# A macaron block (mixture of experts, attention, mixture of experts): down products in float32 with other rings, chunks and store queue

### What is the reference?

```python
# x: (16, 512, 256) float32
def moe(t):                      # 16 experts, each token goes to 4 of them
    tidx, tw = route(t)          # sigmoid scores, 2 of 4 groups, top 4, weights scaled by 2.5
    h  = silu(t @ gate_w[e].T) * (t @ up_w[e].T)      # 128 wide, for every expert e
    yo = h @ down_w[e].T                              # back to 256
    shared = (silu(t @ sh_gate_w.T) * (t @ sh_up_w.T)) @ sh_down_w.T   # 256 wide
    return sum(tw[k] * yo[tidx[k]] for k in range(4)) + shared

def attention(t):                # linear attention over each sequence of 512 tokens, 16 heads of 16
    q = softplus(gelu(t @ q_w1.T + q_b1) @ q_w2.T + q_b2)
    k = softplus(gelu(t @ k_w1.T + k_b1) @ k_w2.T + k_b2)
    v = gelu(t @ v_w.T + v_b);  g = gelu(t @ g_w.T + g_b)
    z = 1 / (q . k.sum(tokens) * scale + 256)
    return ((q (k^T v) * scale + v) * z * g) @ p_w.T + p_b

x = x + 0.5 * moe(layernorm(x))
x = x + attention(layernorm(x))
x = x + 0.5 * moe(layernorm(x))
```

### What was edited?

- The down weights are held once in float32 (`dn`), and the down product is one float32 product per block and weight, not three float16 ones. `h_hi` and `h_lo` fall away; one ring `h` of three float32 buffers takes the place of `sp_g`, `h_hi` and `h_lo`.
- `ybuf` has eight buffers instead of four; the ring of x has three instead of four.
- Each expert layer runs in three chunks of 5, 6 and 5 sequences instead of four of 3, 5, 5 and 3. That makes 56 + 64 + 56 = 176 tiles a layer instead of 40 + 56 + 56 + 40 = 192, or 32 tiles (16 pairs) fewer in all.
- The 16 blocks of zeros behind the experts' rows are issued in four pieces of four, which the plan places singly.
- The store of y is issued from ScalarE's queue, which reads the rows' addresses from the table itself.
- The plan counts 1.3 us for each switch of ScalarE's function table; `softplus` is two pieces, `exp` and `ln`, and `ot` is one piece per half.

```diff
 SLOT = 256
 ROW = 2 * D
-CHUNKS = (3, 5, 5, 3)
+CHUNKS = (5, 6, 5)
 NC = len(CHUNKS)
-RING_X = 4
+RING_X = 3
 RING_W = 8
 RING_S = 3
 RING_F = 1
 LATE, FILL = 1.5, 1.2
 RING_P = 3
-RING_Y = 4
+RING_Y = 8
+RING_H = 3
 GATES, DOWNS, SIDES = 2, 1, 4
+SWITCH = 1.3
...
-        SP=dict(wload=0.5, load=0.5, store=0.5, zero_rows=1.0, tails=24.0, xload=2.6, ystore=0.5),
+        SP=dict(wload=0.5, load=0.5, store=0.5, zero_rows=1.0, tails=6.0, xload=2.6),
-                 silu=0.62, h_hi=0.63, yev=0.62, xta_hi=1.2, gelu=2.0, absolute=1.05, softplus=5.5, gate_gelu=1.9, ot=3.6),
+                 silu=0.62, yev=0.62, xta_hi=1.2, gelu=2.0, absolute=1.05, exp=2.1, ln=2.1, gate_gelu=1.9, ot=1.6, ystore=0.7),
-    MOVES = dict(wload=0.8, load=1.6, store=1.6, zero_rows=14.0, tails=24.0, xload=2.9, ystore=0.85, scatter=1.7, gather=1.7)
+    MOVES = dict(wload=0.8, load=1.6, store=1.6, zero_rows=14.0, tails=6.0, xload=2.9, ystore=0.85, scatter=1.7, gather=1.7)
+    TABLE = dict(sigmoid=("exp", "gelu", "silu"), silu=("silu",), gelu=("gelu",), gate_gelu=("gelu",), exp=("exp",), ln=("ln",))
...
-            piece("tails", q, ("table_cols", q), ("zero_rows", 0))
+            for e in range(0, E, 4):
+                piece("tails", (q, e), ("table_cols", q), ("zero_rows", 0), *[("next", "tails", (q, e - 4))] * (e > 0))
...
-        piece("softplus", n, ("absolute", (n, 0)), ("absolute", (n, 1)))
+        piece("exp", n, ("absolute", (n, 0)), ("absolute", (n, 1)))
+        piece("ln", n, ("exp", n))
...
-        freed = self.h_freed_by.get(g - 3)
-        piece("silu", g, ("gate", g), *[("h_lo", g - 2)] * (g > 1))
+        freed = self.h_freed_by.get(g - RING_H)
+        piece("silu", g, ("gate", g), *[freed] * (g >= RING_H))
         piece("up", g, ("gate", g), *[("prod", g - 1)] * (g > 0))
         piece("prod", g, ("up", g), ("silu", g))
-        piece("h_hi", g, ("prod", g), *[freed] * (g > 2))
-        piece("h_lo", g, ("h_hi", g))
         piece("gate", g + 1, ("up", g), *[("silu", g + 1 - GATES)] * (g + 1 >= GATES))
...
+        if name in self.TABLE and self.table not in self.TABLE[name]:
+            at += SWITCH
...
+        if name in self.TABLE and self.table not in self.TABLE[name]:
+            self.table = self.TABLE[name][0]
...
-        dn_hi = sb("dn_hi", [P, NE, D], F16)
-        dn_lo = sb("dn_lo", [P, NE, D], F16)
+        dn = sb("dn", [P, NE, D])
...
-        sp_g = sb("sp_g", [P, 2, TOK])
-        h_hi = sb("h_hi", [P, 3, TOK], F16)
-        h_lo = sb("h_lo", [P, 3, TOK], F16)
+        h = sb("h", [P, RING_H, TOK])
...
-            def tails(q):
-
-                sp.wait_ge(ends_done, q + 1)
-                if q == 0:
-                    sp.wait_ge(zeros_stored, 16)
-                for e in range(0, E, 4):
-                    _, rows4 = nc.values_load_multi_w_load_instructions(
-                        ends[0:1, q, e:e + 4], engines=[mybir.EngineType.SP], min_val=0, max_val=E * stage[q]["region"] - SLOT,
-                        skip_runtime_bounds_check_because="an expert's rows end within its region, a tile before the next one's")
-                    for row in rows4:
-                        sp.dma_start(xd[q % NC][bass.ds(row, SLOT), :], zeros[:, :]).then_inc(tails_filled, 16)
-
-            row_of = {}
+            def tails(key):
+
+                q, e = key
+                if e == 0:
+                    sp.wait_ge(ends_done, q + 1)
+                    if q == 0:
+                        sp.wait_ge(zeros_stored, 16)
+                _, rows4 = nc.values_load_multi_w_load_instructions(
+                    ends[0:1, q, e:e + 4], engines=[mybir.EngineType.SP], min_val=0, max_val=E * stage[q]["region"] - SLOT,
+                    skip_runtime_bounds_check_because="an expert's rows end within its region, a tile before the next one's")
+                for row in rows4:
+                    sp.dma_start(xd[q % NC][bass.ds(row, SLOT), :], zeros[:, :]).then_inc(tails_filled, 16)
...
-                    row_of[2 * p + a] = found[a]
...
-            def ystore(t):
-                q = plan.stage_of_tile(t)
-                sp.wait_ge(yev_done, t + 1)
-                sp.dma_start(yd[q % NC][bass.ds(row_of.pop(t), SLOT), :].rearrange("(j p) c -> p j c", j=2),
-                             ybuf[:, t % RING_Y].bitcast(U32)).then_inc(y_stored[t % RING_Y], 16)
...
-                pe.wait_ge(hi_done, g + 1)
-                pe.wait_ge(lo_done, g + 1)
+                pe.wait_ge(prod_done, g + 1)
...
-                        w_hi, w_lo = (w[:, bass.ds(e, 1), :].rearrange("p e o -> p (e o)") for w in (dn_hi, dn_lo))
-                        pe.matmul(dst, h_hi[:, g % 3, c], w_hi, start=True, stop=False)
-                        pe.matmul(dst, h_hi[:, g % 3, c], w_lo, start=False, stop=False)
-                        last = pe.matmul(dst, h_lo[:, g % 3, c], w_hi, start=False, stop=True)
+                        w = dn[:, bass.ds(e, 1), :].rearrange("p e o -> p (e o)")
+                        last = pe.matmul(dst, h[:, g % RING_H, c], w, start=True, stop=True)
...
-                        last = three(dst, [(h_hi[:, (g - 1 + s) % 3, c], h_lo[:, (g - 1 + s) % 3, c],
-                                            dn_hi[:, E + s, :], dn_lo[:, E + s, :]) for s in range(SHARED)])
+                        for s in range(SHARED):
+                            last = pe.matmul(dst, h[:, (g - 1 + s) % RING_H, c], dn[:, E + s, :],
+                                             start=(s == 0), stop=(s == SHARED - 1))
...
-            def h_hi_(g):
-                act.wait_ge(prod_done, g + 1)
-                if g >= 3:
-                    act.wait_ge(down_done, nth(*plan.h_freed_by[g - 3]) + 1)
-                act.activation(h_hi[:, g % 3], sp_g[:, g % 2], ACT.Copy).then_inc(hi_done, 1)
-
             def silu(g):
                 act.wait_ge(gate_done, g + 1)
-                if g >= 2:
-                    act.wait_ge(lo_done, g - 1)
-                act.activation(sp_g[:, g % 2], gate_ps[g % GATES][:], ACT.Silu, scale=INV_W).then_inc(silu_done, 1)
+                if g >= RING_H:
+                    act.wait_ge(down_done, nth(*plan.h_freed_by[g - RING_H]) + 1)
+                act.activation(h[:, g % RING_H], gate_ps[g % GATES][:], ACT.Silu, scale=INV_W).then_inc(silu_done, 1)

             def yev(t):
...
+            row_of = {}
+
+            def ystore(t):
+                q = plan.stage_of_tile(t)
+                if t % 2 == 0:
+                    if t == stage[q]["tile"]:
+                        act.wait_ge(tab_done, q + 1)
+                    _, row_of[t // 2] = nc.values_load_multi_w_load_instructions(
+                        tab_of(t // 2, 1), engines=[mybir.EngineType.Activation], min_val=0, max_val=rows_of[q] - SLOT,
+                        skip_runtime_bounds_check_because="the table holds first rows of whole tiles")
+                act.wait_ge(yev_done, t + 1)
+                act.dma_start(yd[q % NC][bass.ds(row_of[t // 2][t % 2], SLOT), :].rearrange("(j p) c -> p j c", j=2),
+                              ybuf[:, t % RING_Y].bitcast(U32)).then_inc(y_stored[t % RING_Y], 16)
...
-                dve.scalar_tensor_tensor(out=sp_g[:, g % 2], in0=up_ps[:], scalar=INV_W, in1=sp_g[:, g % 2],
+                dve.scalar_tensor_tensor(out=h[:, g % RING_H], in0=up_ps[:], scalar=INV_W, in1=h[:, g % RING_H],
                                          op0=ALU.mult, op1=ALU.mult).then_inc(prod_done, 1)
-
-            def h_lo_(g):
-                dve.wait_ge(hi_done, g + 1)
-                dve.tensor_tensor(h_lo[:, g % 3], sp_g[:, g % 2], h_hi[:, g % 3], ALU.subtract).then_inc(lo_done, 1)
```

More of the change, by code:

```diff
@@ L77 @@
     WEIGHT = dict(
-        SP=dict(wload=0.5, load=0.5, store=0.5, zero_rows=1.0, tails=24.0, xload=2.6, ystore=0.5),
-        PE=dict(turn_w=0.9, small=0.4, turnR=1.2, logits=0.9, rank=0.4, turn_tab=0.5, gate=1.6, up=1.6, down=0.85,
+        SP=dict(wload=0.5, load=0.5, store=0.5, zero_rows=1.0, tails=6.0, xload=2.6),
+        PE=dict(turn_w=0.9, small=0.4, turnR=1.2, logits=0.9, rank=0.4, turn_tab=0.5, gate=1.6, up=1.6, down=0.95,
                 turnA=1.2, proj=3.0, second=4.0, gproj=1.6, kv=2.5, z=0.6, apply=2.2, regroup=1.2, out=6.0),
         ACT=dict(small_hi=0.6, w_hi=0.6, w_copy=0.6, norm=2.1, normA=2.1, xs_hi=1.05, xtf_hi=1.03, xtf_lo=1.03, sigmoid=0.9,
-                 silu=0.62, h_hi=0.63, yev=0.62, xta_hi=1.2, gelu=2.0, absolute=1.05, softplus=5.5, gate_gelu=1.9, ot=3.6),
+                 silu=0.62, yev=0.62, xta_hi=1.2, gelu=2.0, absolute=1.05, exp=2.1, ln=2.1, gate_gelu=1.9, ot=1.6, ystore=0.7),
         POOL=dict(rootR=1.7, rootA=1.7, scatter=5.1, gather=5.1),
         DVE=dict(small_lo=0.6, w_lo=0.69, group_p=0.5, stats=1.85, xs_lo=1.25, scores=0.8, groups=1.85, experts=2.3,
-                 slots=1.5, weights=2.2, table_cols=3.7, table=0.3, prod=0.7, h_lo=0.7, shared_sum=0.7, combine=3.3,
+                 slots=1.5, weights=2.2, table_cols=3.7, table=0.3, prod=0.7, shared_sum=0.7, combine=3.3,
```

(56 more changed lines are left out.)

26 lines of the change are left out of this document (11 added, 15 removed).

### What does the profiler show before the change?

One profiled execution on the slowest core, in us unless ns is written; L12 is line 12 of the kernel. 1 busy time (PEld: TensorE's weight loads), 2 busy tenths in 40 slices (PEclk: granted clock), 3 DMA queues, 4 the chain that ended last, 5 costly groups with the idle time before them and its releaser, 6 DMA issues.

```text
span 2263.5 us, 41585 instructions
## 1 busy us (share of the span) xinstructions
PE 1709.3 (76%) x12699; PEld 1280.2 (57%) x12699; DVE 1208.3 (53%) x3475; ACT 1101.3 (49%) x1751; POOL 1129.2 (50%) x1249
## 2 busy tenths in 40 slices
PE   6568788658887689888788888878888877677730
PEld 4345565446666466666566667656665755555510
DVE  6768666535554455557456645545664543431433
ACT  6335444236664267566556665555565533332310
POOL 2776775771225740636355426236356324722676
PEclk9789998879999889999999999889999988998865
DMA  9977998976349963657468756447578789999973
GB/s 323 378 222 203 276 242 247 274 204 134 111 104 240 271 172 99 172 136 164 124 161 210 176 137 185 120 111 187 150 205 213 164 238 233 278 237 222 245 249 114
DMA packets 634971, 448.61 MB, mean 198 GB/s; under 512 B 432759, under 2 KB 591630, under 8 KB 632718
## 3 DMA queue, kind: packets, MB, share of 16 engines
q1 hardware_dynamic: 585426, 311.65, 54.9%
q0 software_dynamic: 49152, 134.28, 19.5%
q10 hardware_dynamic: 188, 0.03, 0.0%
HBM read 135.16 MB, written 243.53 MB: 167 GB/s over the span
## 4 chain that ended last, share of the span: by engine, by line
POOL 28%; PE 22%; issue 16%; DVE 11%; ACT 8%; SPq 8%; DMA 7%; POOLq 0%; DVEq 0%; ACTq 0%
POOL yg L1349 14%; POOL xd L1335 12%; SPq L842 4%; PE bank L861 4%; PE bank L862 4%; PE bank L863 4%; DVE xb L1561 2%; DMA yg<-yd,idx 2%; PE bank L1046 2%; DMA xtp<-xd 2%; PE bank L1003 1%; DVE sp_g L1532 1%; ACT soft L1238 1%; ACT L1200 1%; PE bank L1005 1%
## 5 line engine op out<-in xcount | busy, mean ns | idle before, releaser
L1335 POOL DMA_INDIRECT xd<-xs,idx x512 | 521.9, 1019 | 643.3 <-DVE idx L1483 449.9
L1349 POOL DMA_INDIRECT yg<-yd,idx x512 | 522.0, 1020 | 322.8 <-issue 148.5
L861 PE MATMUL bank<-xtp,gu_hi 128*128 128x256 f16 x1536 | 450.3, 293 | 146.5 <-DVE sp_g L1532 75.2
L862 PE MATMUL bank<-xtp,gu_hi 128*128 128x256 f16 x1536 | 449.0, 292 | 0.0
L863 PE MATMUL bank<-xtp,gu_lo 128*128 128x256 f16 x1536 | 447.9, 292 | 0.0
L1207 ACT ACTIVATE ybuf<-bank 128x512 f32<-128x512 f32 x384 | 228.4, 595 | 388.2 <-PE bank L1005 280.0
L1003 PE MATMUL bank<-dn_hi,h_hi 128*128 x768 | 219.7, 286 | 155.7 <-ACT ybuf L1207 137.1
L1532 DVE SCALAR_TENSOR_TENSOR sp_g<-bank,sp_g 128x512 f32<-128x512 f32 x256 | 176.6, 690 | 294.5 <-PE bank L863 153.0
L1561 DVE SCALAR_TENSOR_TENSOR xb<-yg,comb,xb 128x256 f32<-128x256 f32 x512 | 208.4, 478 | 192.8 <-DMA yg<-yd,idx 192.6
L1537 DVE TENSOR_TENSOR h_lo<-sp_g,h_hi 128x512 f16<-128x512 f32 x256 | 175.5, 689 | 200.2 <-ACT h_hi L1194 196.2
L861 PEld LDWEIGHTS bank<-xtp,gu_hi 128*128 x1536 | 159.5, 104 | 211.5 <-issue 182.3
(11 more groups left out here) (199 smaller groups left out, 3152.0 us busy)
## 6 DMA issues: line engine op xcount, KB each, us to landing
yd<-ybuf SPq DMA_DIRECT2D x384, 256.0 KB
xd<-zeros SPq DMA_DIRECT2D x128, 256.0 KB
xd<-yg SPq DMA_DIRECT2D x4, 4096.0 KB, 18.5
xr<-xb SPq DMA_DIRECT2D x32, 512.0 KB, 4.4
xb<-xr SPq DMA_DIRECT2D x32, 512.0 KB
xb<-in_attn_x_dram SPq DMA_DIRECT2D x16, 512.0 KB
xd<-xs,idx POOLq DMA_INDIRECT x512
yg<-yd,idx POOLq DMA_INDIRECT x512
```

Of the source, the lines that this page charges most:

```text
L861: pe.matmul(out_ap, a_hi, b_hi, start=(i == 0), stop=False)
L862: pe.matmul(out_ap, a_hi, b_lo, start=False, stop=False)
L1335: pool.indirect_dma_start(out=xd[q % NC][:, :], out_offset=bass.IndirectOffsetOnAxis(ap=idx[:, r % SEQS, t, k:k + 1], axis=0), in_=xs[:, r ...
L1349: pool.indirect_dma_start(out=yg[:, half, t % 2, j].bitcast(U32), out_offset=None, in_=yd[q % NC][:, :], in_offset=bass.IndirectOffsetOnAx ...
```

### What were the times without the change?

| quantity | value |
|---|---|
| time, median of 3 runs | 2268.22 us |
| the profiled execution's own time | 2265.22 us |
| its span | 2263.5 us |
| TensorE busy | 1709.3 us (76%) |
| VectorE busy | 1208.3 us (53%) |
| ScalarE busy | 1101.3 us (49%) |
| GpSimd busy | 1129.2 us (50%) |
| mean granted clock of TensorE | 0.889 |
| packets of the hardware queue that sync issues, share of 16 engines | 54.9% |
| packets of GpSimd's indirect transfers, share of 16 engines | 19.5% |
| idle time of ScalarE before an eviction that ended with a store of y | 105.6 us, 37 times |
| `h_hi` on ScalarE, 256 times | 160.1 us |
| `h_lo` on VectorE, 256 times | 175.5 us |
| transposing load issued by sync, 384 times, median of one | 1.255 us |
| store of y issued by sync, 384 times, median of one | 0.377 us |

### Faster or slower?

The kernel now needs 5.5% less time.

The changed kernel takes 2139.61 us (median of 10 runs, 2129.44 to 2158.99) against 2267.13 us for the kernel before (10 runs): the ratio is 0.945, with a 95% interval of 0.9414 to 0.9485. It is faster by 5.5%, which is 125 us of 2267. The profiled executions had spans of 2263.5 and 2129.8 us, 134 us apart.

What follows compares the result with a forecast made beforehand. Before 1800 us TensorE was taken to bound the kernel, after it full transfers. The terms 95 − 31 + 15 + 48 − 51 − 105 − 10 = −39 gave 2229 us, with a range of 2140 to 2310 us.

Steps and rivals of the forecast that it cites:

- 29 us for the chunks: Three longer chunks: first-pair wait +15, end gathers +48, removed pairs −31 and −51, fewer zero blocks −10 us.
- 10 us for the rest: Everything but the chunks: float32 down product +95 us on TensorE, against 105 us of idle time expected back.
- the idle time of TensorE: TensorE-bound stretch: some 12% idle, about 200 us; shorter gate-to-down path, eight y buffers and better plan give 105 us back.
- the later start: Start of a layer: the first pair waits for five routed sequences instead of three, partly filled by other work, +15 us.
- +95 for the float32 product: Down product on TensorE: 0.10 us more for each of two blocks per tile and weight, +95 us.
- −62 for 16 pairs: TensorE work of the 16 removed pairs: 36 products of 0.11 us each, 3.9 us a pair.
- half of the removed pairs as TensorE time in the middle: TensorE-bound stretch: half of the 16 removed pairs, 3.9 us each, gives back about 31 us.
- half in the transfer-bound end: Transfer-bound end: 31 tiles pass in 100 us, so 16 fewer second-layer tiles save about 51 us.
- longer gathers at the end: After the last tile: gathers of five sequences follow instead of three, 24 us per sequence, +48 us.
- fewer blocks of zeros: Zero blocks behind the experts' rows: fewer of them give 10 us.
- 106 us of waiting: Waiting that eight y buffers would mostly remove, part of the 105 us of idle time expected back.
- the way by which the kernel could have ended slower: Stores and address reads on ScalarE delay SiLU and evictions; only a quarter of idle time returns, near 2290 us; slower: 0.32.

### Why the prediction missed

The prediction forecast 2229 us, 39 us less than before, with a range from 2140 to 2310; the kernel took 2139.61 us, a ratio of 0.945, or 125 us less. The direction was right, and the forecast was a third of what came. Differences between two variants below are differences of their ratios to the kernel before, times 2267 us, since they ran on more than one chip; where TensorE's time is split, they are differences between two profiled executions (2263.5 us before, 2129.8 after).

**The main cause, outright.** Two halves of the change each make the kernel about 95 us faster, and overlap when they are together. The three longer chunks alone brought the kernel before from 2268 to 2177 us (ratio 0.9583): 32 tiles of 256 token rows fewer of 384, 72 us less busy TensorE, and 319 instead of 429 us from the last attention to the last eviction. All the other parts, with the four old chunks, brought it to 2174 us (ratio 0.9576), with attention taking 1073 instead of 1244 us. In that half the float32 down product is needed: with three float16 products and their split put back, the changed kernel (six y buffers and the longer chunks in both) went from 2112 to 2183 us, or 66 us by the ratios, 0.9311 and 0.96. The overlap is in attention: it became 66 us shorter by the chunks alone, 171 us by the rest alone, and 168 us by both. The prediction's sum had 29 us for the chunks and 10 us for the rest.

**The failed step in the rest: the idle time of TensorE, and a clock that no term had.** The prediction took 12% of the time before 1800 us as idle, about 200 us, and gave 105 us of it back. The 12% came from one stretch, 800 to 1000 us, where TensorE was busy for 176 of 200 us at a clock of 0.95. Until the end of attention the same trace has 357 us of idle time (1753 less 1396) at a mean clock of 0.91. There the change took 134 us of idle time away, where the sum had 105 less 15 for the later start. And over the whole execution TensorE's busy time at 1.2 GHz fell from 287.5 to 171.5 us; a product starts 0.21 us after the last at that clock and 0.11 us at 2.4 GHz, so that is some 58 us, which the sum put at nothing without a reason. By the parts: all but the chunks took 135 us of idle time and 68 us of lost clock away and added 104 us of work, 99 us less in all, where the prediction had +95 − 105 = −10. TensorE's work itself was forecast well, +95 for the float32 product and −62 for 16 pairs, against +30 measured. Whether the clock rose because TensorE stood idle less is not shown: the changed kernel with float16 products has more idle time than the kernel before (569 and 554 us) and still less busy time at 1.2 GHz (226 and 287.5 us).

**The failed step in the chunks: what the end saves.** The prediction booked half of the removed pairs as TensorE time in the middle (−31 us) and half in the transfer-bound end (−51 us, for 16 fewer tiles in the second layer), with +15 us at the start, +48 us for longer gathers at the end and −10 us for fewer blocks of zeros: −29 us net. Measured alone they gave −95 us (−88 us between the two profiled spans, which the next numbers split). Up to the end of attention it was nearly right: the later start cost 53 us and attention gave 66 back, −13 in all where −16 had been booked (+15 − 31). What failed is the stretch behind. The second layer does have 16 tiles fewer, but the 16 that fall away in the first layer save there too: the kernels with old and new chunks evict as many tiles by the end of attention, 264 and 266, so the new one is 18 tiles further in the second layer by then. What is left over shrinks from 120 to 87. So 33 tiles, not 16, came off the end, at 3.6 us each instead of 3.2, which is 119 us by the rate and 110 us measured. The gathers at the end cost +35 us, less than the 48. That as many tiles are done by the end of attention is what these two traces show, not a rule: in the changed kernel it is 250 with the old chunks and 264 with the new, and the stretch behind shrinks by 110 us there too.

**Float32 product: its price was right, its gain depended on the rest.** The prediction priced it at +95 us on TensorE. It read the gap between starts, 0.33 us for three float16 products against 0.43 us for one float32 product, and that gap is the same in the new trace. The Trainium skill, page "FP8 and Floating Point Precision", section "TensorE Precision Notes", says that true FP32 takes four passes through the array; the trace agrees, since 0.43 us is four times the 0.108 us between float16 products of 256 columns. In the pair of kernels that differ in it alone it made 104 us more work at 2.4 GHz. That the kernel before with the float32 product alone had TensorE busy for 94.8 us more is in part luck: it has 1024 such products and not the 960 of the sum, and less of its time was spent at 1.2 GHz. On the gain, the prediction gave one sum of 105 us for everything. A ScalarE copy and a VectorE operation per unit (a pair of tiles), put back in front of the float32 product in the changed kernel, cost 106 us alone (ratios 0.9311 and 0.978), while the product's format by itself costs 41 us (0.96 and 0.978), a size that a new order alone can make.

**What no term said: the parts need each other.** The float32 product alone made the kernel before 39 us slower (2302 us), and with six y buffers still 0.7% slower (2279 us). It made TensorE busy for 95 us more; with four y buffers and the stores queued on sync, ScalarE waited 205 us for stores, and the new order left GpSimd idle for 152 us ahead of a scatter; attention began at 681 us instead of 510. The 5% between the float32 product with six y buffers (ratio 1.0071) and all parts but the chunks (0.9576) must lie in two more y buffers, the store's queue, the ring of x, the zero blocks in fours and the plan's switch costs and smaller pieces. In the changed kernel the first two gain nothing: six buffers instead of eight were 31 us faster, and the store back on sync 24 us faster. That points to the other three, and to how they order the work, but parts do not add up here, none of the three was run alone, and which one carries it stays open. Fewer loads of ScalarE's function tables do not: 94 and 99. The order alone is a rival for all of it, since the number of y buffers moved the changed kernel by up to 62 us with hardly a wait for a store.

**y buffers and the store's queue.** The prediction counted on eight buffers against 106 us of waiting and on sync issuing fewer things. Waiting did fall to almost nothing, but four buffers cost only 30 us against eight, and ScalarE waited 7.8 us for stores in all with four buffers and the store on its own queue, 18.3 us with eight buffers and the store on sync, against 204.8 us with four buffers and the store on sync in the kernel before with the float32 product. So either remedy takes most of that wait away, and the kernel with both is 24 us slower than the one with eight buffers alone, which can be the plan's order as well. That the second queue gains nothing fits a passage of the Trainium skill, page "DMA: Bandwidth & Descriptors", section "Issuing engines are not separate DMA queues": issuing from several engines saves only sequencer time, because all transfers share the same 16 engines. The trace shows those engines at a DMA share of 1.10 from 1800 to 2000 us with stores on ScalarE's queue.

**The end.** The longer last stretch was foreseen: +48 us predicted, +37 us measured (81 to 118 us). And the way by which the kernel could have ended slower, near 2290 us, with stores on ScalarE holding up its other work, did not come: from 600 to 1400 us TensorE waited 0.8 us for evictions.

### What carries over to other kernels?

When work is removed from a pipeline with a backlog, ask where the backlog stands at the end of the long stage: if the same number of tiles is done by then, as in the kernel before with old and new chunks, every removed tile comes off the tail at the tail's price, not in proportion over the whole run. Before idle time is counted from one stretch, add it up over the whole stage, and look at the granted clock there as well: a change that moves it can be worth as much as one that removes work (58 us here). An operation that is dearer on the busiest engine can still pay if it takes two operations on other engines out of a unit, and can fail to pay on a kernel whose other queues are not ready for it; time it on both. And when one change moves to its own queue what a larger ring already loosens, try each alone: here six buffers, or the store on the old queue, were faster than the full change. Where a plan orders the work anew with each edit, a run that holds the order fixed is needed before a difference of 20 to 60 us is called the price of a part.

### What was not expected of the hardware and the kernel?

- One float32 product alone lowered ScalarE's busy time (1101.3 to 938.6 us) and VectorE's (1208.3 to 1041.7 us) and made the kernel slower.
- The granted clock was higher in kernels with the float32 product: 0.898 against 0.883 with the same path, and 0.916 against 0.889 on the kernel before. The two kernels with the higher clock were the slower ones of their pairs, so its mean over a span is no measure of speed here. The busy time at 1.2 GHz says more: 224 and 226 us in the first pair, 221 and 287.5 us in the second, and 171.5 us in the changed kernel.
- A kernel ordered by a plan answers to a buffer count in jumps: four, six and eight y buffers gave ratios of 0.9583, 0.9311 and 0.945, and the start of attention moved from 584 to 539 and 575 us with them.
